# The last six output tiles of an attention kernel: bias times gate folded into the residual on GpSimd

**Trace summary.** One profiled execution on the slowest core, in us unless ns is written; L12 is line 12 of the kernel. 1 busy time (PEld: TensorE's weight loads), 2 busy tenths in 40 slices (PEclk: granted clock), 3 DMA queues, 4 the chain that ended last, 5 costly groups with the idle time before them and its releaser, 6 DMA issues.

```text
span 1646.9 us, 28715 instructions
## 1 busy us (share of the span) xinstructions
PE 1586.5 (96%) x10753; PEld 730.4 (44%) x10753; DVE 1164.9 (71%) x2499; ACT 937.5 (57%) x1941; POOL 1056.2 (64%) x551
## 2 busy tenths in 40 slices
PE   6899998989999999999999999999999999998998
PEld 3455554534444443444444444444444444443433
DVE  6674535559877877877687777767776777675657
ACT  4354332326575776668576756665675657565640
POOL 2233334105994999499679949895989599985200
PEclk9899999989999999999999999999999999999999
DMA  5554453451014101310311033114213322212224
GB/s 202 177 168 172 133 173 105 125 161 32 32 30 103 36 30 39 78 42 24 97 49 37 14 104 93 62 49 132 73 51 94 87 81 68 77 40 65 84 84 180
DMA packets 118307, 143.44 MB, mean 87 GB/s; under 512 B 8580, under 2 KB 84376, under 8 KB 118168
## 3 DMA queue, kind: packets, MB, share of 16 engines
q1 hardware_dynamic: 118168, 141.60, 27.8%
HBM read 83.63 MB, written 57.67 MB: 86 GB/s over the span
## 4 chain that ended last, share of the span: by engine, by line
PE 59%; POOL 14%; DVE 3%; issue 2%; ACT 0%; DMA 0%; SPq 0%; POOLq 0%; DVEq 0%; ACTq 0%
PE o_ps L1201 13%; POOL acc L1395 12%; PE mx_ps L108 11%; PE st_ps L1165 11%; PE ff_ps L1266 7%; PE ff_ps L1250 6%; PE mx_ps L1219 4%; PE mx_ps L1235 4%; PE st_ps L1168 2%; PE mx_ps L1215 1%; DVE mx L118 1%; DVE den L1469 1%; POOL o L1406 1%; POOL s_tl L1401 0%; DVE acc L1500 0%
## 5 line engine op out<-in xcount | busy, mean ns | idle before, releaser
L1327 ACT ACTIVATE w<-st_ps 128x512 f32<-128x512 f32 (+1 forms) x1152 | 596.1, 572 | 384.4 <-PE st_ps L1165 213.4
L1395 POOL TENSOR_TENSOR acc<-acc,w 128x2048 f32<-128x2048 f32 x142 | 643.4, 4531 | 5.7
L118 DVE TENSOR_REDUCE mx<-mx_ps 128x1 f32<-128x512 f32 x752 | 502.4, 685 | 132.3 <-PE mx_ps L108 124.2
L108 PE MATMUL mx_ps<-kb,qc 96*128 96x512 f16 (+2 forms) x1232 | 423.0, 353 | 6.2 <-PEq L261 5.2
L1165 PE MATMUL st_ps<-qc,kb 98*128 98x512 f16 (+3 forms) x1280 | 355.6, 351 | 8.2 <-ACT w L1327 8.0
L1201 PE MATMUL o_ps<-w,vq 128*32 128x512 f32 (+3 forms) x2560 | 294.9, 542 | 0.0
L116 DVE CUSTOM_DVE_ANT_0 mx_ps<-mx_ps,mask_qk 128x128 f32<-128x128 f32 x480 | 235.5, 494 | 56.4 <-PE mx_ps L108 53.6
L1401 POOL TENSOR_TENSOR s_tl<-q,s_hd 128x256 f16<-128x256 f32 x160 | 112.0, 703 | 223.0 <-ACT s_hd L1356 222.9
L108 PEld LDWEIGHTS mx_ps<-kb,qc 96*128 96x128 f16 x1232 | 117.7, 97 | 216.4 <-DVE mx L118 68.3
L1165 PEld LDWEIGHTS st_ps<-qc,kb 98*128 98x128 f16 x1280 | 118.6, 99 | 163.0 <-ACT w L1327 90.8
L1250 PE MATMUL ff_ps<-xf,fc_T 128*128 128x256 f16 x1280 | 188.9, 272 | 0.0
(11 more groups left out here) (159 smaller groups left out, 1836.8 us busy)
## 6 DMA issues: line engine op xcount, KB each, us to landing
xin<-in_L_attn_X SPq DMA_DIRECT2D x8, 1024.0 KB, 7.3
qk_split<-qk_head SPq DMA_DIRECT2D x64, 128.0 KB
qk_split<-qk_tail SPq DMA_DIRECT2D x64, 128.0 KB
v_split<-v SPq DMA_DIRECT2D x32, 256.0 KB, 3.9
qc<-qk_split SPq DMA_DIRECT2D x32, 256.0 KB, 3.9
vq<-v_split SPq DMA_DIRECT2D x16, 512.0 KB, 5.3
xf<-xf_split SPq DMA_DIRECT2D x16, 512.0 KB, 3.9
gate<-g SPq DMA_DIRECT2D x32, 256.0 KB, 2.2
```

The costliest lines, as they stand in the source:

```text
L108: return nc.tensor.matmul(bank[:, 0:w], q[0:96, h, i * P:(i + 1) * P], k[0:96, h, 0:w], start=True, stop=True)
L118: return nc.vector.tensor_reduce(mx[:, k % 2, c, JT * h + i:JT * h + i + 1], bank[:, 0:w], AX.X, ALU.max)
L1327: nc.scalar.activation(w32[:, n % W_RING, h, 0:cols], st_ps[:, (HQ * n + h) % 3, 0:cols], ACT.Exp, scale=SCALE).then_inc(s_exp, 1)
L1395: nc.gpsimd.tensor_tensor(acc[:], first[:], w32[:, n % W_RING], ALU.add).then_inc(s_add, 1)
```

**Timings so far.**

- time, median of 3 runs: 1646.53 us (1643.53 to 1646.56)
- the profiled execution's own time: 1648.65 us
- its span: 1646.9 us
- busy: TensorE, VectorE, ScalarE, GpSimd: 1586.5, 1164.9, 937.5, 1056.2 us
- 1618 to 1647 us, busy: TensorE, VectorE, ScalarE, GpSimd: 21.03, 21.72, 0.63, 0.00 us
- DMA over that stretch: 227 GB/s
- last matmul of the last tile: starts 1640.53, lasts 0.38 us, to 1640.91
- last VectorE operation: starts 1643.66, lasts 0.69 us, to 1644.35
- last store issued: 1644.4 us

**Computes.**

```python
def _layernorm(x, axis=-1, eps=1e-05):
    m = jnp.mean(x, axis=axis, keepdims=True)
    v = jnp.var(x, axis=axis, keepdims=True)
    return (x - m) / jnp.sqrt(v + eps)

def attention(X, ln_g, ln_b, Wq, bq, Wk, bk, Wv, bv, Wo, bo):     # 16 heads of 32
    Xn = (X - mu) * jax.lax.rsqrt(var + EPS) * ln_g + ln_b
    Q = split_heads(Xn @ Wq + bq)
    K = split_heads(Xn @ Wk + bk)
    V = split_heads(Xn @ Wv + bv)
    scores = jnp.einsum('bhqd,bhkd->bhqk', Q, K) / jnp.sqrt(jnp.float32(D_HEAD))
    scores = jnp.where(causal, scores, jnp.float32(-jnp.inf))
    A = jax.nn.softmax(scores, axis=-1)
    AV = jnp.einsum('bhqk,bhkd->bhqd', A, V)
    ...
    return AV @ Wo + bo

def ffn(x, w_fc, w_proj):                                         # 512 -> 1280 -> 512
    h = jnp.einsum('bsd,hd->bsh', x, ternarize_weight(w_fc))
    h = jnp.square(jax.nn.relu(h))
    return jnp.einsum('bsh,dh->bsd', h, ternarize_weight(w_proj))

x = L0_attn_X                                                     # (2, 2048, 512) f32
xn = _layernorm(x, axis=-1)
s = attention(xn, ...)
g = _silu(ffn(xn, ...))
x = x + s * g
```

**Change tried.** For tiles 26 to 31 GpSimd computes `product = gate * out_bias` and `x += product` into the residual's buffer, one tile after the other, after the last attention step. `product` lies in `acc`. VectorE then makes two operations a tile: from PSUM times scale times gate into `y`, and that plus the folded residual, written to the residual's buffer. The first waits for the fold of its tile. The store goes from the residual's buffer. `y` of tiles 26 to 28 still waits for the stores of earlier tiles; from 29 on it waits for VectorE's own addition three tiles before.

```diff
--- before.py
+++ after.py
@@ -972,6 +972,8 @@
                  ((xf, "p t k n -> p (t k n)", 0), (xf, "p t k n -> p (t k n)", 1))] + [t[:].rearrange("p e n -> p (e n)") for t in (r32, q32)]
         own_g = [t[:].rearrange("p m n -> p (m n)").bitcast(F32)[:, D * e:D * (e + 1)] for t in (s_hd, s_tl) for e in range(2)]
 
+        product = acc[:, 0]
+
         def tile_x(i):
             return own_x[i - OWN] if OWN <= i < OWN + 4 else xt[:, i % 2]
 
@@ -994,6 +996,7 @@
         st_g = [sem(f"st_g{t}") for t in range(2)]
         st_o = [sem(f"st_o{t}") for t in range(2)]
         st_y = [sem(f"st_y{e}") for e in range(3)]
+        st_own, s_folded, s_fold = sem("st_own"), sem("s_folded"), sem("s_fold")
         s_set = sem("s_set")
         s_st, s_exp = sem("s_st"), sem("s_exp")
         s_av, s_oc = sem("s_av"), sem("s_oc")
@@ -1097,7 +1100,10 @@
                 def store_tile(i):
                     finished(i)
                     b, j = divmod(OUT_TILE[i], QB)
-                    sp.dma_start(out[b, j * P:(j + 1) * P, :], y[:, i % 3]).then_inc(st_y[i % 3], 16)
+                    if i < OWN:
+                        sp.dma_start(out[b, j * P:(j + 1) * P, :], y[:, i % 3]).then_inc(st_y[i % 3], 16)
+                    else:
+                        sp.dma_start(out[b, j * P:(j + 1) * P, :], tile_x(i)).then_inc(st_own, 16)
 
                 load_queries(3)
                 load_values(0, 0)
@@ -1134,7 +1140,8 @@
                         for i in range(OWN, NT):
                             load_own_tile(i)
                 for e in range(3):
-                    sp.wait_ge(st_y[e], 16 * len(range(e, NT, 3)))
+                    sp.wait_ge(st_y[e], 16 * len(range(e, OWN, 3)))
+                sp.wait_ge(st_own, 16 * (NT - OWN))
 
             @block.tensor
             def _(pe):
@@ -1416,7 +1423,23 @@
                     pool.wait_ge(s_y2, i + 1)
                     nc.gpsimd.tensor_tensor(y[:, i % 3], y[:, i % 3], xt[:, i % 2], ALU.add).then_inc(s_y3, 1)
 
+                def fold(i):
+
+                    pool.wait_ge(ld_own[i - OWN], 32 if i < OWN + 4 else 16)
+                    if i >= OWN + 4:
+                        pool.wait_ge(s_ga, 2 * BLOCKS)
+                    if i == OWN:
+                        pool.wait_ge(s_turn, TURN["sums", GROUPS_Q - 2] + 1)
+                    if i > OWN:
+                        pool.wait_ge(s_folded, i - OWN)
+                    nc.gpsimd.tensor_tensor(product, tile_gate(i), kept["out_bias"][:], ALU.mult).then_inc(s_fold, 1)
+                    pool.wait_ge(s_fold, i - OWN + 1)
+                    nc.gpsimd.tensor_tensor(tile_x(i), tile_x(i), product, ALU.add).then_inc(s_folded, 1)
+
                 for n in range(-1, N + TAIL):
+                    if n == N:
+                        for i in range(OWN, NT):
+                            fold(i)
                     if n + 1 < N:
                         _, g, parts, _ = ITEMS[n + 1]
                         if 0 < parts[0][0] < summed_keys(g) and n + 1 < QUIET:
@@ -1478,15 +1501,26 @@
                     if i >= LATE:
 
                         dve.wait_ge(s_taken, e + 1)
-                        if i < OWN:
-                            dve.wait_ge(ld_t[i % 2], 32 * (i // 2 + 1))
-                        else:
-                            dve.wait_ge(ld_own[i - OWN], 32 if i < OWN + 4 else 16)
-                        if i >= OWN + 4:
-                            dve.wait_ge(s_ga, 2 * BLOCKS)
-                        nc.vector.tensor_tensor(y[:, i % 3], y[:, i % 3], tile_gate(i), ALU.mult).then_inc(s_gated, 1)
+                        dve.wait_ge(ld_t[i % 2], 32 * (i // 2 + 1))
+                        nc.vector.tensor_tensor(y[:, i % 3], y[:, i % 3], gt[:, i % 2], ALU.mult).then_inc(s_gated, 1)
                         dve.wait_ge(s_gated, i - LATE + 1)
-                        nc.vector.tensor_tensor(y[:, i % 3], y[:, i % 3], tile_x(i), ALU.add).then_inc(s_last, 1)
+                        nc.vector.tensor_tensor(y[:, i % 3], y[:, i % 3], xt[:, i % 2], ALU.add).then_inc(s_last, 1)
+
+                def folded(i):
+
+                    e = TURN["out", i]
+                    dve.wait_ge(s_turn, e + 1)
+                    if i < OWN + 3:
+                        dve.wait_ge(st_y[i % 3], 16 * len(range(i % 3, OWN, 3)))
+                    else:
+                        dve.wait_ge(s_last, i - 3 - LATE + 1)
+                    dve.wait_ge(s_folded, i - OWN + 1)
+                    if i >= OWN + 4:
+                        dve.wait_ge(s_ga, 2 * BLOCKS)
+                    nc.vector.scalar_tensor_tensor(y[:, i % 3], mx_ps[:, e % 3], kept["out_scale"][:], tile_gate(i),
+                                                   ALU.mult, ALU.mult).then_inc(s_taken, 1)
+                    dve.wait_ge(s_taken, e + 1)
+                    nc.vector.tensor_tensor(tile_x(i), tile_x(i), y[:, i % 3], ALU.add).then_inc(s_last, 1)
 
                 def add(n):
                     k, g, parts, _ = ITEMS[n]
@@ -1538,7 +1572,10 @@
                         if part == 4 and n in TAIL_AT and n >= QUIET:
                             output_tail(TAIL_AT[n])
                         if part == 4 and n in OUT_AT:
-                            biased(OUT_AT[n])
+                            if OUT_AT[n] < OWN:
+                                biased(OUT_AT[n])
+                            else:
+                                folded(OUT_AT[n])
                     if n in MAXIMA_END:
                         join_maxima(MAXIMA_END[n])
```

**Effect.** About level: a run takes 0.26% more time than it did.

The changed kernel takes 1650.78 us (median of 13 runs, 1647.33 to 1652.85), the kernel before 1645.71 us beside it (13 runs, 1643.44 to 1646.77). The ratio is 1.0026, 95% interval 1.0017 to 1.0035: slower by a quarter of a per cent. The two medians alone give 1.0031, inside that interval.

A forecast was written before the change was run, and what follows sets the result against it. The prediction took GpSimd's six-fold chain to bound the end: from about 1627, 16.1 us of folds plus VectorE's two operations gave 1644.6 against 1644.35; 4 us of interference made the end about 4 us later: 1650.4 us, range 1646.3 to 1652.8.

The forecast's parts named there:

- VectorE's saved operation gives at most 1.9 us, then TensorE limits.: Last six output tiles: dropping VectorE's gate multiply leaves TensorE limiting, ending about 1642.4 us, some 1.9 us earlier.
- Six folds take 16.1 us of GpSimd's own time, from about 1627 us.: GpSimd in the tail: twelve operations 1.34 us apart after the first gate lands; last fold 1643.1, end 1644.6 without interference.
- VectorE's operations within SBUF hold GpSimd up, eight times about 0.5 us.: During the folds, about eight VectorE operations of 0.69 us stall GpSimd about 0.5 us each, adding 4 us.
- The strongest way to the other side: Short VectorE additions don't hold GpSimd up, or the gate lands earlier; time stays about 1646.8 us (chance of same 0.42).

**Why the prediction was right.**

The forecast was 1650.4 us, 4 us slower; measured were 1650.78 us, a ratio of 1.0026 to the kernel before. In the tail of the traces, from the last 32 denominator matmuls (1615.7 us) to the end of VectorE's last operation, the change costs 4.15 us. A fold is GpSimd's multiplication of gate and bias and its addition to the residual. **The main cause: the two VectorE operations of each of the last six tiles wait for a fold on GpSimd, and the six folds are a chain of twelve operations that can't begin before the first gate lands at 1627.6 and lasts until 1646.87 us, when TensorE has been done since 1642.31.** With the twelve operations left out the kernel's tail was 6.07 us shorter (26.72 against 32.79 us) and its time 0.9985 of the kernel before: everything else in the change is a small gain. That the time agrees within 0.4 us is partly luck: runs of one kernel lie up to 5.5 us apart, and two terms of the sum were off and cancelled, as told below.

**VectorE's saved operation gives at most 1.9 us, then TensorE limits.** Right. With the folds left out the last VectorE operation came 1.92 us earlier, and the chain that ended last ran through 48 matmuls in one go. That VectorE was the limit before holds for its last five tiles, 2.11 us each; ahead of them it had also waited 1.30 us for a store, which the forecast didn't mention and didn't need.

**Six folds take 16.1 us of GpSimd's own time, from about 1627 us.** Right in size: its operations took 1.26 to 1.27 us when undisturbed. The start was 1627.66, 0.7 us later than the 1627 of the sum, while the forecast had leaned to an earlier landing: the issue came at 1621.63 instead of 1621.48, and the landing took 5.96 us. For additions of four times the length, 128x2048, the page of the profile shows 4.53 us on GpSimd, and one on VectorE took 2.29 us. (The Trainium skill, "GPSIMD Engine Reference", section 3.1, gives 4497 ns for GpSimd and 2293 ns for VectorE for such an addition of 2048 float32; the trace agrees with both within 1%.)

**VectorE's operations within SBUF hold GpSimd up, eight times about 0.5 us.** Right in kind and number, too large in size. Eight of the twelve operations were stretched, by 0.26 to 0.53 us. GpSimd was busy for 17.97 us, 17.97 - 12 x 1.27 = 2.7 us more than undisturbed, and the whole chain was 19.2 - 16.1 = 3.1 us longer than forecast without interference, instead of 4. The step had only GpSimd waiting. In the changed kernel's trace, seven of the eight VectorE operations were themselves held up: each ended 0.54 or 0.55 us after the GpSimd operation before it, and only that last half microsecond delayed GpSimd's next one. The estimate came from a pair in which VectorE's operation, of 2.29 us, had started first. So the interference was forecast 0.9 us too large, while the start came 0.7 us later and the last fold was followed by 1.7 us instead of 1.5; this cancelled, and the sum is better than its terms.

**That it is the second SBUF input which does it** was shown by a kernel that leaves VectorE's product of scale and gate in PSUM: its six tile additions, now with one input from PSUM, left GpSimd at 1.26 to 1.27 us from its fifth operation on and stayed at 0.69 us themselves; the tail was 2.0 us shorter than that of the changed kernel (30.77 against 32.79 us). The time was 1.0013 of before (interval 1.0001 to 1.0024), still slower, as six folds last too long even so and TensorE was late as well. (The Trainium skill, "SBUF — State Buffer", section "SBUF: two separate sides", calls the port pair that VectorE and GpSimd share "an exclusive lock, not a bandwidth split", taken for the whole instruction by whichever comes first, a VectorE operation with two SBUF inputs or one of GpSimd that reads SBUF. By that rule both sides wait, each for the other's end; these traces agree, with 1.26 against 1.59 us on GpSimd and 0.69 against 0.97 to 1.75 us on VectorE.)

**What the forecast left out** is that side of VectorE. In the changed kernel the last normalisation of the attention output took 1.75 us instead of 0.68 and the operation behind it 0.97 instead of 0.69, so that TensorE stood idle 3.23 instead of 1.88 us ahead of tile 28; this cost nothing only because the folds were later still. It isn't small elsewhere: the kernel before, with the same twelve GpSimd operations writing to scratch that nothing waits for, became slower by a ratio of 1.0036, 6.18 us in the tail. That is more than the 4.15 us of the change itself, by one trace of each; the intervals of the ratios (1.0023 to 1.0049 and 1.0017 to 1.0035) overlap. And with the fold for the last three tiles alone, which was expected to win 1.9 us, the time stayed where it was (ratio 0.9999, tail 0.16 us longer): the folds were ready in time, but GpSimd's six operations stretched VectorE's by 3.6 us.

The strongest way to the other side had two halves: that short additions don't disturb GpSimd, which the same runs refute, and that the gate lands earlier than thought, where it landed later.

**What to carry to other kernels.**

Before work is handed to an idle engine, lay its whole chain on the time axis: from the landing of its first input, times its own duration per piece (here 2.7 us a tile against the 2.6 us in which TensorE delivers one), to the moment the last piece is wanted. Then count on the other engine's side as well: in these traces each VectorE operation with two tensors in SBUF that came while a GpSimd operation ran waited for its end. An operation whose second operand stayed in PSUM avoided that, and it can be tried with a few lines.

**What the runs showed of the hardware.**

- The hindrance is mutual and goes by whole instructions. A blocked VectorE addition ended 0.54 us after the GpSimd operation before it (1639.53 against 1638.99 in the changed kernel); a GpSimd operation that then had to wait took 1.59 instead of 1.27 us. The records here show a blocked operation as a longer one, not as idle time before it, so a view of idle times doesn't list it.
- A VectorE operation with one tensor from PSUM and one from SBUF neither waits nor hinders: 0.75 or 0.76 us for the evacuation with the gate and 0.69 us for the addition in the kernel with the product in PSUM, where GpSimd was busy until 1642.37 us.
- In the two traces (product left in PSUM, folds that nobody waits for) in which TensorE stood idle for 4.18 and 4.19 us ahead of tile 28, its granted clock fell from 1.00 soon after it resumed, to 0.72 on average over 6 us: after the first few matmuls of the next tile they came 0.43 us apart instead of 0.22, which is 1.2 instead of 2.4 GHz, and the twelve of that tile took 4.27 us instead of 2.59. After 3.23 us of idleness in the changed kernel, and 1.88 us before, it stayed at 1.00.
